# Summing while comparing: the digit comparison of an edge sort in the form with an accumulator output

## The chip, the cores and the metric

One core of a Trainium2 chip runs the whole kernel. The metric is the device time of one execution in microseconds (us); the kernel before takes 5880.95 us (median of three runs, 5880.04 to 5888.17).

## The reference

A two-layer graph network on 6250 nodes with 128 channels and 200000 edges, pre-norm with residuals. Cut to what matters:

```
h = relu(layernorm(x))
x = x + attention_layer(h, edges)     # alpha = leaky_relu(s_src[src] + s_dst[dst]), softmax over src, sum into dst
h = relu(layernorm(x))
x = x + message_layer(h, edges)       # msg = relu([h[src], h[dst], edge_attr] @ W1 + b1) @ W2 + b2, sum into src
```

The edges come sorted by `dst`. Both the softmax and the second sum go by `src`, so the kernel first brings the edges into the order of their `src`. What it computes in the changed stage is, for each edge, the slot at which its record (edge attributes, four attention scores, low part of `src`, both parts of `dst`) is put.

## The kernel before

The kernel runs in stages, one block of five engine queues after another: a preparation that counts, per group of 1024 edges, how many edges each node has; a short one that turns counts into base addresses; the sort (lines 508 to 694); a softmax over the sorted records; a weighted sum; the second layer's gather loop; the output product.

The sort runs over NG = 196 groups of 1024 edges (G = 8 columns of 128). For each group:

- The sync queue (SP) loads rows of digits, spread over partitions, two groups ahead at most (buffers by parity): `hx_row` (122 partitions by 1024, bf16), `low_row`, and `pre`, the counts in front of the group. A load waits for the semaphores of the comparison (`s_hx`), of ScalarE's first pass (`s_far`) and of the table (`s_tab`).
- VectorE, in `prepare` (line 608), compares each partition's row of digits with that partition's own digit, a column of one number: `hx` is 1 where they are equal. This is line 612, one instruction a group. It raises `s_hx`.
- ScalarE, in `lows`, makes the one-hot `low` in two passes (lines 558 and 560), each over 2048 elements.
- TensorE, in `matched`, multiplies `hx` by itself, so that equal digits within a column of 128 edges show as a sum (lines 662 and 666); in `looked` it looks up the table and the scores with `hx` and `low` (lines 676 to 679).
- ScalarE turns the matches into 0 and 1 (`equal`, line 571); in front of that, in the same queue, it waits until the slot of records four groups back has been scattered (`s_sc`), and starts the load of the edge attributes into it.
- VectorE, in `finish`, sums `equal` to `rank` (line 627, twice), reduces the looked-up banks (line 630, four times), adds the counts to the running table between the first two (line 618), copies the fields of the record (lines 637, 638 and 640) and writes `place` (line 641).
- GpSimd (POOL) starts eight indirect DMAs a group (line 594), one for each column of 128 records, as soon as `place` is there and the attributes have landed.

VectorE's order is `prepare` of group g + 1, then `finish` of group g, in one queue. Four slots of records (DEEP = 4) lie between VectorE and POOL.

Of the kernel before, what the change touches and what calls it, by code (L numbers as in the profile page):

```python
# [22 lines left out]
F32 = mybir.dt.float32  # L23
# [3 lines left out]
ALU = mybir.AluOpType  # L27
# [3 lines left out]
P = 128  # L31
# [6 lines left out]
NG = -(-EDGES // GE)  # L38
# [16 lines left out]
R_FINE, R_DST, R_END, ROWS = NB + 8, NB + 24, 2 * NB + 24, 6  # L55
# [26 lines left out]
def first(k, n=1):  # L82

    return isinstance(k, int) and k < n
# [20 lines left out]
def row(ap, *dims):  # L105
    return ap.unsqueeze(1).to_broadcast(list(dims))
# [6 lines left out]
def build(nc, x, src, dst, src_t, dst_t, ea, W, att, bias, W1, b1, W2, b2, out):  # L113
# [12 lines left out]
    with ExitStack() as top:  # L126
        def sb(name, shape, dt, ctx=top):
            return ctx.enter_context(nc.sbuf_tensor(name, shape, dt))

        def pb(name, ctx, dt=F32):  # L130
            return ctx.enter_context(nc.psum_tensor(name, [P, 2048 // (4 if dt == F32 else 2)], dt))

        def sem(name):
            return top.enter_context(nc.semaphore(name))
# [20 lines left out]
        with ExitStack() as edges:  # L155
# [8 lines left out]
            digit = sb("digit", [P, 1], F32, edges)  # L164
# [343 lines left out]
            with ExitStack() as ctx:  # L508
                NBANK, DEEP = G // 2, 4
                hx_row = sb("hx_row", [P, 2, GE], BF16, ctx)  # L510
                hx = sb("hx", [P, 2, GE], BF16, ctx)
# [7 lines left out]
                place = sb("place", [P, DEEP, G], I32, ctx)  # L519
                rec = sb("rec", [P, DEEP, G, REC], F32, ctx)  # L520
                minus_two = sb("minus_two", [P, 1], F32, ctx)
                minus_part = sb("minus_part", [P, 1], F32, ctx)
                rk = [pb(f"rk{k}", ctx) for k in range(2)]
                lk = [pb(f"lk{k}", ctx) for k in range(NBANK)]
# [3 lines left out]
                s_hx, s_low, s_tab = sem("digits_ready"), sem("low_onehot_ready"), sem("table_ready")  # L528
# [72 lines left out]
                @block.vector  # L601
                def _(v):
                    v.memset(minus_two[:, :], -2.0).then_inc(s_m2, 1)
                    v.tensor_scalar(minus_part[:, :], part[:, 0:1], -1.0, None, ALU.mult).then_inc(s_m2, 1)
                    v.tensor_copy(tab[:, 1, G - 1, :], base[:, :]).then_inc(s_m2, 1)
                    v.wait_ge(s_m2, 3)

                    def prepare(g, par):
                        v.wait_ge(s_ld[par], (g - par) * 56 + 112)
                        if not first(g, 2):  # L610
                            v.wait_ge(s_lk, (g - 1) * NBANK)
                        v.tensor_scalar(hx[0:R_END, par, :], hx_row[0:R_END, par, :], digit[0:R_END, 0:1], None, ALU.is_equal
                                        ).then_inc(s_hx, 1)

                    def table(g, par):
                        if not first(g):
                            v.wait_ge(s_tab, g)
                        v.tensor_tensor(tab[:, par, :, :], pre[:, par, :].rearrange("p (j a) -> p j a", j=G),
                                        row(tab[:, 1 - par, G - 1, :], P, G, NB), ALU.add).then_inc(s_tab, 1)

                    def finish(g, at, last=False):
                        par = at % 2
                        for k in range(2):
                            v.wait_ge(s_eq, g * 2 + (k + 1))
                            if k == 0 and not first(g, 2):
                                v.wait_ge(s_rec, g - 1)
                            v.tensor_reduce(rank[:, par, k * HG:(k + 1) * HG], equal[:, k, :, :], X, ALU.add).then_inc(s_rank, 1)  # L627
                        for b in range(NBANK):
                            v.wait_ge(s_lk, g * NBANK + (b + 1))
                            v.tensor_reduce(look[:, par, 2 * b:2 * b + 2, :].rearrange("p j f -> p (j f)"),  # L630
                                            lk[b][:, 0:2 * LK].rearrange("p (f a) -> p f a", a=NB), X, ALU.max).then_inc(s_red, 1)
                            if b == 0 and not last:
                                table(g + 1, 1 - par)
                        one = bass.ds(g, 1)
                        if not first(g, DEEP):
                            v.wait_ge(s_sc[at], (g - at) * (4 * G))
                        v.tensor_copy(rec[:, at, :, F_LOW:F_IDX], meta[:, one, :, :].rearrange("p o j f -> p (o j) f"))
                        v.tensor_copy(rec[:, at, :, F_IDX].bitcast(I32), dst_i[:, one, :].rearrange("p o j -> p (o j)"))
                        v.wait_ge(s_red, g * NBANK + NBANK)
                        v.tensor_copy(rec[:, at, :, F_SD:F_SD + HEADS], look[:, par, :, 1:HF])  # L640
                        v.tensor_tensor(place[:, at, :], look[:, par, :, 0], rank[:, par, :], ALU.add).then_inc(s_rec, 1)

                    prepare(0, 0)
                    table(0, 0)
                    for k in range(DEEP):
                        prepare(k + 1, (k + 1) % 2)
                        finish(k, k)
                    with v.Fori(1, NG // DEEP - 1) as i:
                        for k in range(DEEP):
                            prepare(i * DEEP + (k + 1), (k + 1) % 2)  # L650
                            finish(i * DEEP + k, k)
                    for k in range(DEEP):
                        if k < DEEP - 1:
                            prepare(NG - DEEP + k + 1, (k + 1) % 2)
                        finish(NG - DEEP + k, k, last=k == DEEP - 1)

                @block.tensor
# [636 lines left out]
        with ExitStack() as ctx:  # L1294
            DEEP = 2
# [87 lines left out]
```

## Time and profile before

| | us |
|---|---|
| median of three runs | 5880.95 |
| the profiled execution | 5881.77 |
| its span | 5880.0 |
| VectorE busy over the span | 3805.5 |
| POOL busy over the span | 3336.3 |
| POOL line 594, 1568 scatters, busy | 1517.8 |
| VectorE line 612, 196 comparisons, busy | 97.9 |

The sort lies between 423.0 us, where the first comparison starts, and 2432.5 us, where the last scatter starts. Times in rows are microseconds from the start of the span unless a column says ns.

### The profile page before, as it was taken

How to read it: one execution, taken by the hardware profiler on the slowest of the kernel's cores; microseconds unless marked ns; L12 is line 12 of the kernel's file. 1: busy time of each engine (PE TensorE's matmuls, PEld its weight loads, DVE VectorE, ACT ScalarE, POOL GpSimd, SP SyncE). 2: the span in 40 equal slices, each digit the busy share in tenths (PEclk: the TensorE clock that was granted, in tenths of full speed). 3: DMA queues.
4: the chain of work that ended last, by engine and by line, in shares of the span. 5: the costliest groups of instructions: out<-in, count | busy, mean ns of one | idle time of the engine just before them, and what ended most of it. 6: DMA issues, size and time to landing. Idle time of an engine off the chain costs nothing. (4 is left out here: it accounts for less than half of the span.)

```text
span 5880.0 us, 110731 instructions
## 1 busy us (share of the span) xinstructions
PE 4392.8 (75%) x23630; PEld 3470.2 (59%) x23827; DVE 3805.5 (65%) x7129; ACT 2408.9 (41%) x3697; POOL 3336.3 (57%) x3490
## 2 busy tenths in 40 slices
PE   3668777777777777202999947888888888888886
PEld 3556666666666666202888824666666666666665
DVE  7665444444444444188999856777777777777774
ACT  2435555555555545113666612333333333333332
POOL 1227777777777777700000004777777777777772
PEclk9988888888888888656999979999999999999998
DMA  9836555565555555990000044555555555555556
GB/s 256 339 96 154 139 141 140 141 141 140 142 138 141 142 142 140 60 54 0 0 0 0 6 112 129 139 137 140 140 139 139 140 139 139 137 142 139 139 137 96
DMA packets 1028261, 725.54 MB, mean 123 GB/s; under 512 B 763114, under 2 KB 845860, under 8 KB 1028108
## 3 DMA queue, kind: packets, MB, share of 16 engines
q1 hardware_dynamic: 685580, 387.14, 29.8%
q0 software_dynamic: 131616, 276.04, 17.3%
q10 hardware_dynamic: 211040, 62.08, 4.4%
q8 instruction: 9, 0.15, 0.0%
q14 instruction: 16, 0.13, 0.0%
HBM read 563.04 MB, written 161.88 MB: 123 GB/s over the span
## 5 line engine op out<-in xcount | busy, mean ns | idle before, releaser
L1140 POOL DMA_INDIRECT g_q<-q_d,g_rec x1664 | 1692.0, 1017 | 1612.2 <-DMA g_lrow<-low_row_d 1110.9
L594 POOL DMA_INDIRECT rec_d<-rec,place x1568 | 1517.8, 968 | 517.3 <-issue 515.4
L1257 PE MATMUL g_hp<-pw,g_mix 128*128 x3328 | 937.2, 404 | 299.8 <-DVE g_q L1166 267.3
L1221 ACT ACTIVATE g_hid<-g_q 128x512 f32<-128x512 f32 x832 | 523.7, 629 | 1508.1 <-DVE g_q L1166 1169.4
L1177 DVE TENSOR_TENSOR agg<-agg,g_ap 128x256 f32 x1664 | 697.6, 419 | 576.9 <-PE g_ap L1268 350.2
L679 PE MATMUL lk<-tab_sd,low 128*128 128x196 f32 x3136 | 1055.5, 424 | 0.0
L1257 PEld LDWEIGHTS g_hp<-pw,g_mix 128*128 128x128 f32 x3328 | 565.4, 189 | 665.5 <-issue 621.6
L627 DVE TENSOR_REDUCE rank<-equal 128x4 f32<-128x512 bf16 x392 | 262.1, 684 | 1006.2 <-ACT equal L571 980.7
L1268 PE MATMUL g_ap<-g_hid,g_oh 128*128 128x256 f32 x3328 | 878.4, 387 | 30.7 <-DVE agg L1177 11.4
L676 PE MATMUL lk<-mask,hx 122*128 122x245 bf16 x1568 | 481.7, 307 | 423.3 <-ACT low L560 423.3
L1268 PEld LDWEIGHTS g_ap<-g_hid,g_oh 128*128 128x128 f32 x3328 | 599.1, 190 | 181.8 <-issue 109.7
L954 PE MATMUL e_acc<-e_oh_w,e_oh_low 128*128 128x196 f32 x3328 | 596.2, 336 | 92.5 <-DVE e_oh_w L939 92.5
L571 ACT ACTIVATE equal<-rk,minus_two 128x512 bf16<-128x512 f32 x392 | 261.1, 685 | 946.2 <-DMA rec_d<-rec,place 584.0
L678 PEld LDWEIGHTS lk<-tab,low 128*128 128x128 f32 x3136 | 576.7, 229 | 112.5 <-issue 51.7
L954 PEld LDWEIGHTS e_acc<-e_oh_w,e_oh_low 128*128 128x128 f32 x3328 | 547.1, 190 | 141.3 <-DVE e_oh_w L939 141.3
L678 PE MATMUL lk<-tab,low 128*128 128x49 f32 x3136 | 582.4, 272 | 0.0
L679 PEld LDWEIGHTS lk<-tab_sd,low 128*128 128x128 f32 x3136 | 574.9, 229 | 0.0
L1166 DVE TENSOR_TENSOR g_q<-g_hp,g_q 128x512 f32<-128x512 f32 x832 | 569.0, 684 | 6.6 <-DMA g_q<-q_d,g_rec 3.9
L630 DVE TENSOR_REDUCE look<-lk 128x10 f32<-128x490 f32 x784 | 483.4, 658 | 0.0
L676 PEld LDWEIGHTS lk<-mask,hx 122*128 122x128 bf16 x1568 | 172.2, 110 | 456.5 <-DVE look L630 451.9
L558 ACT ACTIVATE low<-low_row,minus_part 128x2048 f32<-128x2048 bf16 x196 | 391.0, 1995 | 35.9 <-DMA pre_in<-pre_d 35.9
L560 ACT ACTIVATE low<-low,ones 128x2048 f32<-128x2048 f32 x196 | 392.3, 2002 | 6.4
(231 smaller groups left out, 4754.7 us busy)
## 6 DMA issues: line engine op xcount, KB each, us to landing
low_row<-rows_d SPq DMA_DIRECT2D x392, 256.0 KB
rec_d<-pad SPq DMA_DIRECT2D x64, 936.0 KB, 5.6
g_rec<-rec_d SPq DMA_DIRECT2D x208, 288.0 KB
rec<-in_ea ACTq DMA_DIRECT2D x196, 256.0 KB
hx_row<-rows_d SPq DMA_DIRECT2D x392, 98.0 KB
g_lrow<-low_row_d SPq DMA_DIRECT2D x208, 128.0 KB
g_q<-q_d,g_rec POOLq DMA_INDIRECT x1664, 2.8
rec_d<-rec,place POOLq DMA_INDIRECT x1568
```

The source lines that it names most:

```text
L594: pool.indirect_dma_start(rec_d, bass.IndirectOffsetOnAxis(ap=place[0:n, at, j:j + 1], axis=0), rec[0:n, at, j, :], None).then_inc(s_sc[at ...
L630: v.tensor_reduce(look[:, par, 2 * b:2 * b + 2, :].rearrange("p j f -> p (j f)"), lk[b][:, 0:2 * LK].rearrange("p (f a) -> p f a", a=NB), ...
L676: pe.matmul(to, hx[0:R_END, par, slots], mask[0:R_END, :], start=True, stop=False, skip_group_check=True)
L678: pe.matmul(to[:, 0:NB], low[:, par, 0, slots], of, start=False, stop=True, skip_group_check=True)
L679: mm = pe.matmul(to[:, NB:LK], low[:, par, 1, slots], tab_sd[:, :, :].rearrange("p h a -> p (h a)"), start=False, stop=True, skip_group_ch ...
L954: mm = pe.matmul(acc[:, 0:HEADS * NB], oh_low[:, par, j, :], oh_w[:, par, j, :, :].rearrange("p h a -> p (h a)"), start=first(g) and j == ...
L1140: pool.indirect_dma_start(qg[:, par, j, :], None, q_d, bass.IndirectOffsetOnAxis(ap=rec[:, par, j, F_IDX:F_IDX + 1].bitcast(I32), axis=0)) ...
L1166: v.tensor_tensor(qg[:, par, 2 * u:2 * u + 2, :], hp[u][:, :].rearrange("p (k f) -> p k f", k=2), qg[:, par, 2 * u:2 * u + 2, :], ALU.add) ...
L1177: v.tensor_tensor(to, to, ap[j // 2 % 2][:, j % 2 * HID:(j % 2 + 1) * HID], ALU.add).then_inc(s_agg, 1)
L1221: act.activation(hid[:, u, :, :], qg[:, par, 2 * u:2 * u + 2, :], ACT.Relu).then_inc(s_hid, 1)
L1257: mm = pe.matmul(hp[u][:, k * HID:(k + 1) * HID], mix[:, par, 2 * u + k, :], pw[:, bass.ds(b[k], 1), :].rearrange("p o f -> p (o f)"), sta ...
L1268: mm = pe.matmul(ap[u % 2][:, k * HID:(k + 1) * HID], oh[:, par, 2 * u + k, :], hid[:, u, k, :], start=True, stop=True)
```

## The change

The comparison on line 612 keeps its operands and its result `hx` and takes an accumulator output besides: over each partition's 1024 results it also forms the sum, and puts it into one column of a new tile `found` (128 by 4, 32-bit floats). The column is the group's number modulo four. Nothing reads `found`. All else stays.

```diff
+                found = sb("found", [P, DEEP], F32, ctx)
...
-                    def prepare(g, par):
+                    def prepare(g, par, at):
...
-                        v.tensor_scalar(hx[0:R_END, par, :], hx_row[0:R_END, par, :], digit[0:R_END, 0:1], None, ALU.is_equal
-                                        ).then_inc(s_hx, 1)
+                        v.tensor_scalar(hx[0:R_END, par, :], hx_row[0:R_END, par, :], digit[0:R_END, 0:1], None, ALU.is_equal, ALU.add,
+                                        accum_out=found[0:R_END, at:at + 1]).then_inc(s_hx, 1)
...
-                            prepare(i * DEEP + (k + 1), (k + 1) % 2)
+                            prepare(i * DEEP + (k + 1), (k + 1) % 2, (k + 1) % DEEP)
```

The other calls of `prepare` get the third argument in the same way.

## Rows read from the trace of the kernel before

**Rows 1.** Busy time by stretch: start:end, length, then each engine's busy time (instructions)
```profile
420.00:2434.00 2014.00, 1532.15 (x9604) 1297.36 (x9800) 956.74 (x2352) 1022.48 (x784) 1517.76 (x1568) 0.83 0.56 139
```

**Rows 2.** POOL by line: busy us, mean ns, idle us before and its releasers
```profile
L594 POOL DMA_INDIRECT rec_d<-rec,place x1568 | 1517.8, 968 | 517.3 <-issue 515.4 <-DVE place L641 1.5 <-DMA rec_d<-rec,place 0.3
```

**Rows 3.** Waits of POOL, 423 to 2560: us in total, times, longest us
```profile
POOL rec_d L594 <- DVE place L641: 1.5, 5, 0.3
```

**Rows 4.** The tile place: ns min/median/max, first and last start
```profile
L594 POOL DMA_INDIRECT rec_d<-rec,place x1568: 899/958/1358, 437.8 to 2432.5; - x196
L641 DVE TENSOR_TENSOR place<-look,rank x196: 150/159/266, 436.6 to 2401.2; 128x8 int32<-128x8 f32 x196
```

**Rows 5.** Instructions in order of time, 443 to 454: start, length, [idle before]
```profile
444.60 0.16 DVE L641 TENSOR_TENSOR place<-look,rank 128x8 int32<-128x8 f32 x1
444.67 0.48 DVE L612 TENSOR_SCALAR hx<-hx_row,digit 122x1024 bf16<-122x1024 bf16 x1
...
445.48 0.69 DVE L627 TENSOR_REDUCE rank<-equal 128x4 f32<-128x512 bf16 x1 [0.33 <-ACT equal L571]
...
448.91 1.99 ACT L558 ACTIVATE low<-low_row,minus_part 128x2048 f32<-128x2048 bf16 x1
449.04 0.69 DVE L627 TENSOR_REDUCE rank<-equal 128x4 f32<-128x512 bf16 x1 [2.88 <-ACT equal L571]
...
451.11 1.74 SPq L545 DMA_DIRECT2D hx_row<-rows_d  x4
...
452.66 0.20 DVE L641 TENSOR_TENSOR place<-look,rank 128x8 int32<-128x8 f32 x1
```

**Rows 6.** The same view, 422.5 to 438, the first group
```profile
422.97 0.48 DVE L612 TENSOR_SCALAR hx<-hx_row,digit 122x1024 bf16<-122x1024 bf16 x1 [7.32 <-DMA pre_in<-pre_d]
423.38 0.56 DVE L618 TENSOR_TENSOR tab<-pre_in,tab 128x392 f32<-128x392 f16 x1
423.92 0.63 PE L666 MATMUL rk<-hx 73*128 73x128 bf16 x4 [12.69 <-DVE hx L612]
...
425.81 0.48 DVE L612 TENSOR_SCALAR hx<-hx_row,digit 122x1024 bf16<-122x1024 bf16 x1 [1.88 <-DMA pre_in<-pre_d]
426.91 0.67 ACT L571 ACTIVATE equal<-rk,minus_two 128x512 bf16<-128x512 f32 x1
427.06 0.39 PE L676 MATMUL lk<-mask,hx 122*128 122x245 bf16 x1 [2.51 <-ACT low L560]
...
427.61 0.69 DVE L627 TENSOR_REDUCE rank<-equal 128x4 f32<-128x512 bf16 x1 [1.31 <-ACT equal L571]
...
437.77 1.17 POOL L594 DMA_INDIRECT rec_d<-rec,place  x1 [39.39 <-issue]
```

**Rows 7.** Line 612: ns min/median/max; who waited for it (us, times)
```profile
L612 DVE TENSOR_SCALAR hx<-hx_row,digit x196: 472/486/700, 423.0 to 2382.3; 122x1024 bf16<-122x1024 bf16 x196
...
  PE rk L666: 12.7, 1
```

**Rows 8.** VectorE by line, the whole span: busy us, mean ns | idle before
```profile
L627 DVE TENSOR_REDUCE rank<-equal 128x4 f32<-128x512 bf16 x392 | 262.1, 684 | 1006.2 <-ACT equal L571 980.7 <-issue 25.3
...
L358 DVE TENSOR_TENSOR oh_low<-low_src,iota_g 128x1024 bf16<-128x1024 bf16 x196 | 136.5, 696 | 81.5 <-PE hist L371 81.3
...
L802 DVE TENSOR_TENSOR_SCAN al<-fwd,hd 128x1664 f32<-128x1664 f32 x4 | 14.2, 3602 | 0.0
...
L347 DVE TENSOR_REDUCE st<-sq 128x49 f32<-128x6272 f32 x1 | 6.7, 6686 | 0.0
```

**Rows 9.** In order of time: a scatter that starts within line 612
```profile
611.03 0.49 DVE L612 TENSOR_SCALAR hx<-hx_row,digit 122x1024 bf16<-122x1024 bf16 x1 [0.31 <-issue]
...
611.13 1.22 POOL L594 DMA_INDIRECT rec_d<-rec,place  x1 [0.30 <-issue]
```

**Rows 10.** In order of time: a scatter that starts within line 618
```profile
1291.34 0.56 DVE L618 TENSOR_TENSOR tab<-pre_in,tab 128x392 f32<-128x392 f16 x1
1291.37 1.36 POOL L594 DMA_INDIRECT rec_d<-rec,place  x1 [0.30 <-issue]
```

More of the change, by code:

```diff
@@ L641, in finish @@
                         v.tensor_tensor(place[:, at, :], look[:, par, :, 0], rank[:, par, :], ALU.add).then_inc(s_rec, 1)
-                    prepare(0, 0)
+                    prepare(0, 0, 0)
                     table(0, 0)
                     for k in range(DEEP):
-                        prepare(k + 1, (k + 1) % 2)
+                        prepare(k + 1, (k + 1) % 2, (k + 1) % DEEP)
                         finish(k, k)
@@ L653, in _ @@
                         if k < DEEP - 1:
-                            prepare(NG - DEEP + k + 1, (k + 1) % 2)
+                            prepare(NG - DEEP + k + 1, (k + 1) % 2, (k + 1) % DEEP)
                         finish(NG - DEEP + k, k, last=k == DEEP - 1)
```

## Prediction

> **What bounds the kernel now.** I read the busy time by stretch first, then POOL's lines and waits, then the order of time inside the sort. In the sort, 420 to 2434 us, no engine is full by the busy times: TensorE 1532 of 2014 us, POOL 1518, ScalarE 1022, VectorE 957 [rows 1]. But POOL's figure leaves out what it spends between two scatters. A scatter takes 968 ns in the mean, and its idle time is put down almost wholly to "issue", that is to nothing that the profile shows [rows 2]: less the 39.39 us in front of the first scatter [rows 6], 517.3 leaves 478 us over 1567 gaps, or 0.305 us each. So POOL goes from scatter to scatter in 1.27 us, eight times a group, 10.2 us a group, and from the first start at 437.8 to the last at 2432.5 [rows 4] there are 1994.7 us for 1567 steps, which is 1.273 us each: no time is left over for anything else. POOL waited for `place` five times, never over 0.3 us, which is the gap that it has anyway [rows 3]. POOL's sequence of scatters is the path of this stage.
>
> VectorE, where the change is, runs ahead of it. The tightest place is the first groups, where the four slots of records are still free and nothing holds the other engines back: there `place` follows `place` in 452.66 - 444.60 = 8.06 us [rows 5], against POOL's 10.2. The lead grows by some 2 us a group until the slots are full; from then on ScalarE, which waits for a slot to be scattered, slows the rest to POOL's pace. At the end of the stage the last `place` starts at 2401.2; the last scatter starts at 2432.5 [rows 4], the first of its eight seven steps earlier, not later than 2424, so about 22 us lie between them.
>
> **The change part by part.** It removes 196 plain comparisons of 486 ns median [rows 7], and adds 196 of the form that sums. No DMA, no wait and no semaphore is added; nobody reads the sum. SP's loads, which wait for `s_hx` among others, are queued behind it as before.
>
> The price of the new form isn't in the trace. From below: a bf16 instruction of 1024 elements from two tensors takes 696 ns (line 358, [rows 8]), and a form that kept its present pace takes 486. At one element after the other: two reductions over 512 and 6272 elements take 684 and 6686 ns (lines 627 and 347, [rows 8]), a slope of 6002 / 5760 = 1.042 ns and 150 ns besides, so 1024 elements take 1.22 us. From above: a scan over 1664 elements, which carries a running value, takes 3602 ns (line 802, [rows 8]), 2.07 ns an element beyond the 150, so 1024 take 2.27 us. If the sum is written by an instruction of its own, that is a column out, near the 0.16 us of `place` [rows 4]. I take 1.22 + 0.16 = 1.38 us, since a sum along the row is what the reductions do; bounds 0.49 and 2.43. That is 0.90 us more a group, 196 x 0.90 = 176 us of VectorE's time in all (0 to 380).
>
> What of it is on the path: nothing. First, in VectorE's own queue behind it stands the first `rank` of the group, which comes 0.33 us after the comparison's end in the tight groups and waits for ScalarE; with 1.38 us it would start at 444.67 + 1.38 = 446.05 instead of 445.48 and end at 446.74. The second `rank` starts at 449.04 after 2.88 us of idle time, for `equal`, which ScalarE makes from TensorE's work [rows 5]. So the tight groups have 0.33 + 2.88 = 3.2 us of idle time to swallow 0.90, or 1.94 at the upper bound. Over all groups VectorE idles 980.7 us in front of `rank` for ScalarE [rows 8], 5.0 us a group. Second, TensorE needs the new `hx` only in the next group's products, and it waited for it once in the whole sort, 12.7 us at the very start [rows 7]. Third, SP's load of the next rows starts at 451.11, right behind ScalarE's first pass, which ends at 450.90 [rows 5]; the comparison had ended at 445.15, 6 us before.
>
> The start is the one place where a delay could reach POOL. The first comparison would end at 422.97 + 1.38 = 424.35, the table behind it at 424.9; TensorE's matches, now at 423.92 and 0.63 us long, would be there at about 425.5, and ScalarE turns them at 426.91, after its own two passes. The look-up that needs the table starts at 427.06. The second comparison, which waits for a DMA until 425.81, would end at 427.19, and `rank` starts at 427.61 [rows 6]. Every term is hidden; even with 2.43 us only that `rank` would move, by 1 us or so, and the second `rank` of that group waits for ScalarE again. The first scatter stays at 437.77.
>
> A gain is possible where a VectorE instruction now holds up a scatter. The scatter that started at 611.13, 0.10 us into a comparison, took 1.22 instead of 0.96 us [rows 9]; one at 1291.37, just within the table's addition, took 1.36 [rows 10]. I went through the whole stage: 80 scatters start within a comparison, and only three of them are over 0.99 us (1.22, 1.12, 1.03); together 0.5 us. All hold-ups of every kind are worth 968 - 958 (mean less median, [rows 2, 4]) = 10 ns x 1568 = 16 us, nearly all at the table's addition, which stays. So the change gives back 0.5 us at most of its own.
>
> The Trainium skill ("SBUF — State Buffer", section "Who interferes with whom") says that VectorE's two-port modes and GpSimd shut each other out for a whole instruction, and that the accumulator form of `tensor_scalar` never enters such a mode. By that rule the form should lose its pace but free POOL; the trace agrees only weakly that the plain form shuts POOL out, with those three scatters of 80. The time by it is that of the last rival below.
>
> The sum: 5881.77 us for the profiled execution (span 5880.0 and 1.8 around it), + 0 - 0.5 = 5881.3. It lies 0.8 us over the median of 5880.95, whose runs spread from 5880.04 to 5888.17; I forecast 5881.
>
> **The rivals.**
>
> *The new form holds POOL up* (slower). The table's addition, two inputs, 0.56 us, delays a scatter that starts inside it by up to 1.358 - 0.958 = 0.40 us [rows 4, 10]. With a window h and steps of 1.27 us the mean delay is h x h / 2.54 a group: 0.063 us for h = 0.40, 12.3 us over 196 groups, which fits the 16 us found. If the summing form held POOL in the same way, h would be 1.22 - 0.16 = 1.06 us, 0.44 us a group, 87 us: 5968; at two elements a step, 0.70 us, h = 0.54 and 22 us: 5903. It decides from about 0.4 us of hold on. For it: the form is new here. Against it: it still reads one tensor and a column, and the reduction on line 627 too reads one tensor and goes element by element, 392 times at 684 ns [rows 8], and the scatters' median beside it stays at 958 [rows 4].
>
> *The longer instruction comes onto the path* (slower): 176 us, 6057. It would need POOL to wait for `place`, so the lead of 22 us would have to go; with 3.2 us of cover in the tightest group it can't.
>
> *The form costs nothing at all* (it keeps its pace and the sum comes beside it): 5881 too, told from my forecast only by line 612's own duration.
>
> *The hold-ups go* (faster). If the plain comparison held every scatter that starts inside it, h would be 0.49 - 0.16 = 0.33 us, 0.043 us a group and 8.4 us in all to be freed: 5873. If through a shift in phase all scatters ran at 958 ns, 16 us go: 5865. For it, the three scatters of 80; against it, the other 77, and that the addition on line 618, where most of the loss lies, comes after the second `rank`, which the comparison does not move. The rule of the Trainium skill cited above is this rival's first form.
>
> **How the numbers follow.** No change, with hidden cost of whichever size: 0.89 (of it 0.08 for the form that keeps its pace). POOL held up: 0.06; onto the path: 0.01. The hold-ups go: 0.04. A difference under 0.2%, 11.8 us, can't be told from none here. So faster 0.04, same 0.89, slower 0.07. The range reaches down to near the freed POOL and up to where the cheap end of the held POOL comes near: 5866 to 5897.
>
> **What would show it.** Line 612 at 1.1 to 1.4 us instead of 0.49 (a column written beside it or not); VectorE's busy time up by 120 to 180 us; the idle time in front of `rank` down by as much; the scatters still at 958 ns in the median, the first start at 437.8 and the last near 2432. It is wrong if the scatters' mean goes over 0.98 us, if POOL's waits for `place` exceed a few us, or if the stage ends over 12 us earlier or later.

## The result and the profile after

The changed kernel takes 5893.76 us (median of 20 runs, 5884.64 to 5897.94) against 5882.27 us of the kernel before (20 runs, 5876.18 to 5891.12): ratio 1.0015, 95% interval [1.0009, 1.0021]. Its profiled execution takes 5886.05 us, 4.3 more than that of the kernel before. The time is inside the range and the change is under the 0.2% that the prediction took as none, but it isn't nothing: the interval lies clear of 1.

The changed kernel's busy time in the sort, by stretch:

```profile
420.00:2434.00 2014.00, 1529.60 (x9604) 1294.76 (x9800) 1111.08 (x2548) 1022.15 (x784) 1515.53 (x1568) 0.83 0.56 139
```

VectorE by line in the sort (busy us, mean ns | idle before):

```profile
L628 DVE TENSOR_REDUCE rank<-equal 128x4 f32<-128x512 bf16 x392 | 261.8, 684 | 848.5 <-ACT equal L572 841.8 <-issue 6.7
L613 DVE TENSOR_SCALAR_CACHE_REDUCE hx<-hx_row,digit 122x1024 bf16<-122x1024 bf16 x196 | 250.2, 1276 | 23.4 <-issue 14.5 <-DMA pre_in<-pre_d 8.9
L613 DVE DVE_READ_ACCUMULATOR hx<-hx_row,digit 122x1 f32 x196 | 16.0, 82 | 0.0
```

The tile `place` (ns min/median/max, first and last start):

```profile
L595 POOL DMA_INDIRECT rec_d<-rec,place x1568: 900/962/1362, 438.0 to 2429.9; - x196
L642 DVE TENSOR_TENSOR place<-look,rank x196: 151/161/254, 436.8 to 2398.5; 128x8 int32<-128x8 f32 x196
```

Line 612 is 613 now, and two instructions: the comparison with the sum, 1.276 us, and a read of the accumulator, 0.082 us. VectorE's busy time in the sort is up by 1111.08 - 956.74 = 154 us [rows 1], and its idle time in front of `rank` is down by 1006.2 - 848.5 = 158 us [rows 8]. POOL's first scatter starts at 438.0 against 437.8 and its last at 2429.9 against 2432.5 [rows 4]: the stage that the change touches is 2.8 us shorter. So the loss is somewhere else. From the last scatter to the first sum of the second layer's gather loop the changed kernel takes 0.6 us more; the gather loop's own sums (line 1177 before, 1178 after), in both kernels, before first:

```profile
L1177 DVE TENSOR_TENSOR agg<-agg,g_ap x1664: 406/420/423, 3601.3 to 5821.6; 128x256 f32 x185
...
  PE g_ap L1268: 350.2, 442
  issue: 211.7, 391
```

```profile
L1178 DVE TENSOR_TENSOR agg<-agg,g_ap x1664: 405/421/423, 3599.3 to 5825.7; 128x256 f32 x185
...
  PE g_ap L1269: 448.0, 572
  issue: 121.2, 261
```

From first to last they take 2220.3 us before and 2226.4 after, 6.1 us more, in a loop whose code is the same in both. The indented rows say what VectorE's idle time in front of them was put down to: 98 us more waiting for TensorE, some 90 us less for nothing that the profile shows.

What moved is seen in the order of time. One iteration of the loop (two groups of 1024 edges, 143 instructions on VectorE), before and after, VectorE only:

```profile
4489.30 0.69 DVE L1166 TENSOR_TENSOR g_q<-g_hp,g_q 128x512 f32<-128x512 f32 x1
4490.90 0.42 DVE L1177 TENSOR_TENSOR agg<-agg,g_ap 128x256 f32 x1 [0.92 <-PE g_ap L1268]
...
4492.17 0.68 DVE L1166 TENSOR_TENSOR g_q<-g_hp,g_q 128x512 f32<-128x512 f32 x1
4493.43 0.42 DVE L1177 TENSOR_TENSOR agg<-agg,g_ap 128x256 f32 x1 [0.57 <-issue]
```

```profile
4490.08 0.68 DVE L1167 TENSOR_TENSOR g_q<-g_hp,g_q 128x512 f32<-128x512 f32 x1
4491.80 0.42 DVE L1178 TENSOR_TENSOR agg<-agg,g_ap 128x256 f32 x1 [1.04 <-issue]
...
4493.07 0.68 DVE L1167 TENSOR_TENSOR g_q<-g_hp,g_q 128x512 f32<-128x512 f32 x1
4494.21 0.42 DVE L1178 TENSOR_TENSOR agg<-agg,g_ap 128x256 f32 x1 [0.46 <-issue]
```

Before, the second pair is the slow one (1.26 us from start to start); after, it is 1.14, and the first has gone from 1.60 to 1.72. A delay of some 0.12 us has gone to an earlier place. With the register, branch and wait instructions of VectorE's program included, it can be put on one step. The table has the median over 101 iterations, from the start of an instruction to the start of the next, in ns; a loop's steps are counted from its branch:

```
step of the loop   before  changed  shift12  sum5  shift128  sum_pad116
50th                   73      200      200    73        73          73
62nd                  287      162      164   164       268         268
82nd                  347      348      348   453       347         347
added in front          0       12       12   108       128         128
```

(The last four columns are experiments below.) The slow step moves towards the loop's beginning by as many steps as instructions were added to VectorE's program in front of the loop, and comes in again from its end, 128 steps on: 62 - 12 = 50, 62 - 108 + 128 = 82, 62 - 128 + 128 = 62. The change adds one accumulator read at each of the twelve places where `prepare` stands in the program.

### The profile page after: what moved, and what is told of

It reads as the page before. It is cut to its first block and busy times, and to the rows that moved or that the text cites. A ratio compares the mean times of both kernels' runs of the same rounds, so it can differ in the third digit from the quotient of the medians.

```text
span 5884.0 us, 110927 instructions
## 1 busy us (share of the span) xinstructions
PE 4405.1 (75%) x23630; PEld 3474.0 (59%) x23827; DVE 3960.4 (67%) x7325; ACT 2410.1 (41%) x3697; POOL 3340.4 (57%) x3490
## 5 line engine op out<-in xcount | busy, mean ns | idle before, releaser
L628 DVE TENSOR_REDUCE rank<-equal 128x4 f32<-128x512 bf16 x392 | 261.8, 684 | 848.5 <-ACT equal L572 841.8
```

## The experiments

The main theory is that the sum's cost is hidden, as predicted, and that the loss is the slow step's new place. The rivals: the form itself costs in the sort; or it is nothing but scatter between runs. The first four expectations were written before the slow step was found: what they call the theory is a hidden cost and no loss, their rival 1 is later code that is shifted, of which the slow step is the closer account, and their rival 2 is the form. Kernels that were measured together share one chip and the runs of the kernel before.

**The change once more**

> The changed kernel once more, beside the kernel before on one chip. Theory (hidden cost): the sort itself is paced by POOL's scatters, and line 613 at 1.28 + 0.08 us adds nothing; if the 0.15% seen over 20 runs is a matter of where and when the runs were made, the ratio here is 1.000 within 0.001. Rival 1 (shifted code): the twelve added accumulator reads in VectorE's program move all its later code, and the second layer's gather loop goes some 6 us slower; ratio 1.0010 to 1.0020. Rival 2 (the form): the summing form itself costs some 9 us in the sort; the last scatter then starts 9 us later than before.

Ratio 1.0016 [1.0007, 1.0025] (5890.01 against 5877.75 us). The sort's scatters run from 435.2 to 2424.8, 1989.6 us against 1994.7 [rows 4], and the gather loop's sums from 3593.0 to 5821.2, 2228.2 against 2220.3. So it's no scatter between runs, and it isn't in the sort: rival 2 falls.

**The plain comparison twice**

```diff
+                        v.tensor_scalar(spare[0:R_END, par, :], hx_row[0:R_END, par, :], digit[0:R_END, 0:1], None, ALU.is_equal)
                         v.tensor_scalar(hx[0:R_END, par, :], hx_row[0:R_END, par, :], digit[0:R_END, 0:1], None, ALU.is_equal
                                         ).then_inc(s_hx, 1)
```

> The plain comparison twice a group, once into a spare tile that nobody reads: the same number of added instructions as the change (twelve in the program, 196 run), 0.49 us more a group, and no summing form. Theory (hidden cost): 1.000 within 0.001. Rival 1 (shifted code): 1.0010 to 1.0020, as the change, with the loss in the gather loop and not in the sort. Rival 2 (the form): no loss, 1.000.

Ratio 1.0037 [1.0024, 1.0051], above what every theory gave. Rival 1 is borne out as far as it goes (sums from 3607.3 to 5834.3, 2227.0 us, 6.7 more). Most of the rest is in the sort, which is 9.5 us longer (first to last scatter 2004.2 us):

```profile
L595 POOL DMA_INDIRECT rec_d<-rec,place x1568 | 1527.3, 974 | 518.0 <-issue 516.5 <-DVE place L643 1.2 <-DMA rec_d<-rec,place 0.3
```

The scatters take 974 ns in the mean against 968 [rows 2], 9.5 us in all, and POOL waits no longer than before. Of the 111 scatters that start within one of the two comparisons, 57 are held (over 0.99 us), by 12.7 us together; with one comparison it was 3 of 80. The plain form does hold POOL, and two in a row do it far more than twice as much. The trace says why. A scatter that is held takes what is left of the comparison and 0.83 us more, so it loses something when more than some 0.13 us of the comparison are left (0.96 less 0.83). Here is one that starts 0.15 us into the second comparison, and below it one that starts 0.17 us into the changed kernel's summing form and loses nothing:

```profile
1061.98 0.61 DVE L613 TENSOR_SCALAR spare<-hx_row,digit 122x1024 bf16<-122x1024 bf16 x1 [0.28 <-issue]
1062.52 0.47 DVE L614 TENSOR_SCALAR hx<-hx_row,digit 122x1024 bf16<-122x1024 bf16 x1
...
1062.67 1.14 POOL L595 DMA_INDIRECT rec_d<-rec,place  x1 [0.31 <-issue]
```

```profile
1791.19 1.28 DVE L613 TENSOR_SCALAR_CACHE_REDUCE hx<-hx_row,digit 122x1024 bf16<-122x1024 bf16 x1 [0.34 <-issue]
1791.36 0.96 POOL L595 DMA_INDIRECT rec_d<-rec,place  x1 [0.30 <-issue]
```

In the kernel before, 77 of the 80 scatters start in the first 0.06 us of the comparison (18, and there it is the comparison that takes some hundredths of a microsecond longer) or in its last 0.16 us (59, with little left to wait for); the three between are all held. With two comparisons in a row 43 start further inside, 38 of them in the second after the first has ended, and all 43 are held. So it's the place at which the scatters happen to start that makes one plain comparison cheap here.

**Twelve instructions, and the plain comparison**

```diff
                         finish(NG - DEEP + k, k, last=k == DEEP - 1)
+                    for k in range(12):
+                        v.memset(found[:, k:k + 1], 0.0)
```

> The plain comparison as before, and twelve memsets of one column on VectorE behind the last group of the sort, where it idles some 30 us: later code is moved by twelve instructions, the sort is as before. Theory (hidden cost): 1.000 within 0.001. Rival 1 (shifted code): 1.0010 to 1.0020, with the loss in the gather loop. Rival 2 (the form): 1.000.

Ratio 1.0017 [1.0008, 1.0026]: the whole loss of the change, without the summing form and with the sort as it was (first to last scatter 435.0 to 2430.3, 1995.3 us). The sums take 2225.5 us, and the slow step is the 50th, as in the changed kernel:

```profile
L1180 DVE TENSOR_TENSOR agg<-agg,g_ap x1664: 405/421/423, 3596.8 to 5822.3; 128x256 f32 x185
```

This is rival 1, shown: instructions added in front are enough for the loss.

**The sum five times**

```diff
+                        for c in range(1, 5):
+                            v.tensor_scalar(spare[0:R_END, c - 1, par, :], hx_row[0:R_END, par, :], digit[0:R_END, 0:1], None,
+                                            ALU.is_equal, ALU.add, accum_out=found[0:R_END, c * DEEP + at:c * DEEP + at + 1])
```

> The summing form five times a group, four of them into spare tiles that nobody reads: 5 x 1.36 = 6.8 us a group for 0.49. Theory (POOL paces, VectorE has 3.2 us of cover in a loop that takes 8.06 us when nothing holds it): the loop becomes 8.06 + 6.3 - 3.2 = 11.2 us against POOL's 10.2, so VectorE's chain takes over and the kernel is 1.0 x 196 = 200 us slower, about 6080 us; POOL then waits for place in nearly every group. Rival (every microsecond of the comparison counts): 196 x 6.3 = 1235 us, 7115 us. Rival (POOL paces whatever VectorE does): 5882 us.

5940.69 us, 1.0105 [1.0086, 1.0123]: 63 us lost instead of 200, 45 of them in the sort, and POOL waits for `place` in 77 groups instead of nearly all. The gather loop, with the slow step at the 82nd place, takes 2229.1 us, 8.7 more than before. VectorE's rows of this kernel in the sort:

```profile
1411.67 1.27 DVE L617 TENSOR_SCALAR_CACHE_REDUCE hx<-hx_row,digit 122x1024 bf16<-122x1024 bf16 x1
1412.87 0.08 DVE L617 DVE_READ_ACCUMULATOR hx<-hx_row,digit 122x1 f32 x1
1412.87 1.27 DVE L632 TENSOR_REDUCE rank<-equal 128x4 f32<-128x512 bf16 x2
...
1417.08 0.16 DVE L646 TENSOR_TENSOR place<-look,rank 128x8 int32<-128x8 f32 x1
1417.19 1.28 DVE L615 TENSOR_SCALAR_CACHE_REDUCE spare<-hx_row,digit 122x1024 bf16<-122x1024 bf16 x1
```

The form takes 1.27 us, but the next instruction starts 1.20 us after it, and the accumulator read delays nothing: `rank` starts with it. In the queue the form costs 1.20 us, not the 1.36 of the expectation, and the plain one 0.41 (422.97 to 423.38, [rows 6]). VectorE has no gap left here: 5 x 1.20 us and 4.3 for the rest (1412.87 to 1417.19) make 10.3 us a group, a little over POOL's 10.2.

**The change and 116 instructions, 128 in all**

The same memsets as above, 116 of them, in the changed kernel.

> The change, and 116 memsets of one column on VectorE behind the last group of the sort, where it idles: with the twelve accumulator reads that makes 128 added instructions in front of the gather loop. In the traces of the runs so far one step of VectorE's gather loop (143 instructions) takes 126 ns more than its like: the 62nd in the kernel before, the 50th with 12 instructions added in front, the 82nd with 108 added (the sum five times: 62 - 108 + 128). Theory (a place in the program every 128 instructions costs VectorE some 126 ns, and its position in the loop decides): with 128 added it is back at the 62nd, the gather loop is back at 2220 us, the sort some 5 us shorter through the scatters that the plain form held, and the kernel some 5 us faster than before: ratio 0.9985 to 0.9998. Rival (more instructions in front cost, whatever their number): the gather loop 6 to 9 us longer or more, ratio 1.001 or over.

Ratio 0.9996 [0.9987, 1.0005]; the slow step is the 62nd again, the sums take 2218.0 us, and the scatters run from 435.0 to 2427.2, 1992.2 us:

```profile
L1181 DVE TENSOR_TENSOR agg<-agg,g_ap x1664: 408/421/423, 3596.1 to 5814.1; 128x256 f32 x185
```

The loss is gone with 116 more instructions in the program; the rival falls. The gain of 5 us is not shown by the times.

**128 instructions, and the plain comparison**

> The plain comparison as before, and 128 memsets of one column at the same place. Theory (position every 128 instructions): as the kernel before, ratio 1.000 within 0.0007, the slow step at the 62nd instruction of the loop. Rival (more instructions in front cost): as the twelve memsets or worse, 1.0017 or over.

Ratio 0.9998 [0.9989, 1.0007], the slow step the 62nd, sums from 3608.3 to 5824.8, 2216.5 us. As the theory has it.

**The change and 12 instructions, 24 in all**

> The change and twelve memsets, 24 added instructions in all: the slow step moves to the 38th instruction of the gather loop, while VectorE is busy with a half of the one-hot for 0.49 us and before a wait. Theory (position decides): the 126 ns are hidden there, the gather loop is at 2220 us or below, and the ratio is 0.997 to 0.9998 with the sort's 5 us. Rival (more instructions in front cost): ratio over 1.001, and worse than the twelve alone.

Ratio 0.9994 [0.9985, 1.0003]; the sums take 2222.4 us, 2 more than before, where the theory gave 2220 or less, and 3 to 6 less than with the step at the 50th place; none of the three steps above is slow. Its ratio is the lowest of the summing kernels, but can't be told from the kernel before, nor from the run with 128.

**The sum six times**

> The summing form six times a group. In the run with five, the forms follow each other in 1.20 us from start to start, not 1.36, and the rest of VectorE's chain takes 4.27 us a group without a gap. Theory (VectorE's chain is then the path of the sort): 6 x 1.20 + 4.27 = 11.47 us a group against POOL's 10.17, so the sort takes 196 x 11.47 = 2248 us from the first to the last place, some 250 us more than before, and the kernel about 6140 us. Rival (the loop of the engines without hindrance, 8.06 + 6.95 - 3.2 = 11.8 us): 6205 us.

One run, 6166.89 us: between the two figures. POOL waits for `place` in nearly every group now (in the row: us, times, longest us), so VectorE's chain is the path:

```profile
POOL rec_d L596 <- DVE place L646: 315.5, 178, 2.1
```

VectorE itself idles some 28 us in the 2300 of the sort. The 132 added instructions try the rule of the slow step once more: it gives the 58th place, and the trace has the 57th step at 215 ns for 109. The order of starts is not quite that of the program: between iterations it differs by a place or two. The gather loop's sums take 2217.9 us.

**The comparison with two tensor inputs**

```diff
-                        v.tensor_scalar(hx[0:R_END, par, :], hx_row[0:R_END, par, :], digit[0:R_END, 0:1], None, ALU.is_equal
-                                        ).then_inc(s_hx, 1)
+                        v.tensor_tensor(hx[0:R_END, par, :], hx_row[0:R_END, par, :], digit[0:R_END, 0:1].to_broadcast([R_END, GE]),
+                                        ALU.is_equal).then_inc(s_hx, 1)
```

> The comparison as a form with two tensor inputs, the second one the digit's column read again for each element: about as long as the summing form (1.2 us at one element a step), no accumulator, no instruction added to the program. Theory (a form with two inputs holds a scatter that starts inside it, as the table's addition does, and the summing form does not): h = 1.06 us, 0.44 us a group, scatters at 1.02 us in the mean, the sort some 87 us longer, the kernel about 5965 us, ratio 1.014. Rival (the length alone matters, or nothing): as the change without its twelve instructions, ratio 0.999 to 1.000, scatters at 0.965.

Ratio 1.0164 [1.0145, 1.0182], 5968.32 us. Its rows for the comparison and for POOL:

```profile
L612 DVE TENSOR_TENSOR hx<-hx_row,digit x196: 1210/1225/1300, 417.0 to 2476.1; 122x1024 bf16<-122x1024 bf16 x196
```

```profile
L594 POOL DMA_INDIRECT rec_d<-rec,place x1568 | 1619.2, 1033 | 516.2 <-issue 514.7 <-DVE place L641 1.2 <-DMA rec_d<-rec,place 0.3
```

The form is as long as the summing one, and POOL waits for `place` no more; but the scatters take 1033 ns instead of 968, 101 us in all, and the time is up by 97. The prediction priced a form that holds POOL at 87 us. (Its 5968 us is met to the digit by chance: the kernel before takes 5871.72 us beside this run.) All 152 scatters that start further inside this comparison are held, each for what is left of it and 0.83 us, as behind the plain form. The summing form of the same length costs POOL nothing, so the length isn't what matters.

The gather loop's sums take 2220.4 us here, with the sort 100 us longer and no instruction added: the loop does not feel when the sort ends. By the place of the slow step, the four profiles that have it at the 62nd take 2216.5 to 2220.4 us there, and the four that have it at the 50th 2225.5 to 2228.2.

**The change and 30 instructions, 42 in all**

> The change with 30 memsets behind the sort, 42 added instructions: the slow step goes from the 62nd to the 20th instruction of the gather loop, right behind the issue of a half of the one-hot, which VectorE works at for 0.49 us. Theory (position decides, and work in progress covers it): the gather loop within 3 us of 2220, the sort 5 us shorter, ratio 0.998 to 1.000. Rival (12 to 108 added instructions cost whatever the place): 1.001 to 1.002.

Ratio 1.0001 [0.9992, 1.0010]; the gather loop's sums take 2219.5 us, as the theory has it. The sort is no shorter here than before: in this profile the table's addition happened to hold scatters by 12.8 us, against 9 to 11 in four of the other five with the sum, and the scatters' median is 962 ns against 958.

**The change and 71 instructions, 83 in all**

> The change with 71 memsets, 83 added instructions: the slow step at 62 - 83 + 128 = the 107th, behind the issue of another half of the one-hot. Theory (position decides, covered by work in progress): as with 42, ratio 0.998 to 1.000. Rival: 1.001 to 1.002.

Ratio 1.0016 [1.0007, 1.0026]: a miss of the forecast. The gather loop is as short as said (sums from 3601.2 to 5817.2, 2216.0 us), but another loop has lost 11.7 us, that of the weighted sum with 17 instructions on VectorE. The rows of one of its lines, before and in this kernel:

```profile
L934 DVE TENSOR_TENSOR e_oh_high<-s_high_dst,iota_b x208: 556/566/569, 2747.9 to 3370.1; 128x392 f32<-128x392 bf16 x104
...
  PE e_acc L954: 36.4, 103
```

```profile
L938 DVE TENSOR_TENSOR e_oh_high<-s_high_dst,iota_b x208: 558/566/569, 2740.2 to 3374.1; 128x392 f32<-128x392 bf16 x104
...
  PE e_acc L958: 48.5, 103
```

Its eleventh step takes 214 ns instead of 104 in the median (104 to 110 in all others): the slow step lies inside this short loop now, where in all other kernels it lay outside. Some 0.11 us in each of 102 iterations makes 11.2 of the 11.7 us, so nothing hides it there. That fits the theory, but was read after the fact: the forecast had considered one loop only.

## Why the prediction came out right, and where it didn't

- **POOL paces the sort, and VectorE's cost is hidden.** Right, and shown from both sides: 154 us more work in the change leave the stage 2.8 us shorter; with five sums a group VectorE's chain just reaches POOL's pace, and with six it is the path.
- **The price of the form**, 1.38 us, bounds 0.49 to 2.43. Measured 1.28 and 0.08. But I added durations where starts count: in the queue it is 1.20 us, 0.79 more than the plain form and not 0.90. Hidden here, this error made the loss forecast for five sums some three times too large.
- **"The start is the one place where a delay could reach POOL": hidden.** Right: 438.0 instead of 437.8.
- **"So the change gives back 0.5 us at most of its own."** Mis-sized, since I had counted only scatters that start within a comparison. A scatter already under way can be held too when a comparison starts: 172 were under way in the kernel before, and lost 2.2 us together. In the three profiles with the plain form once, both kinds make some 3 us; in the six with one sum, under 1. From first to last scatter, ends included, the plain ones take 1996.6 us in the mean (1995.6 to 1998.1), the summing ones 1993.2 (1990.5 to 1996.5). So the sort gains some 2 to 4 us, by means whose single profiles overlap. The rest of what the scatters lose, 9 to 14 us, is at the table's addition in both, as predicted.
- **The rule on who shuts POOL out.** The Trainium skill ("SBUF — State Buffer", "Who interferes with whom") counts two-port forms, which `tensor_scalar` can enter, as shutting GpSimd out, and the accumulator form of `tensor_scalar` as not. Forms with two inputs in SBUF contend, by the same section, with GpSimd instructions that read SBUF; it also tells of a probe in which `tensor_tensor` did not stall DMA. The trace agrees on the sum (965 to 969 ns a scatter with 194 to 197 starting within it, and at most 0.3 us lost on them). On the two inputs it agrees that they contend, and not with the probe (1033 ns a scatter). On the plain form the prediction read its trace wrongly when it said that it "agrees only weakly": of the scatters that start after the first 0.085 us and before the last 0.165 us of a plain comparison, 60 of 61 are held in the four kernels that have it, once or twice. The other 77 of the prediction's 80 start where little or nothing is left to hold, so they say nothing against the rule. Its price for that rival, 8.4 us, had the starts spread evenly; that they are not, and that so little could be given back, was luck.
- **"No DMA, no wait and no semaphore is added", and a sum that puts every stage behind the sort at nothing.** This step failed, though the time stayed in the range: the gather loop takes 6.1 us more in the profile. I priced the accumulator read as a step in its queue and not as an instruction in the program. No rival named it, so it is luck that the loss was too small to leave the range. With the sort some 2 to 4 us shorter, it made a kernel slower by 0.15% out of one that would be level, as the run with the sum and 128 added instructions is.
- **A difference under 0.2% can't be told from none.** Twenty runs each could.

What stays open: the profiled executions show 5 to 8 us of loss in the gather loop with 12 added instructions, while the times differ by 9 to 12 us; no run of these kernels that took as long as their median left a trace. What makes VectorE pause every 128 instructions of its program was not tried either, only that it does, where, and what it costs. And why the scatters start so often in the first or last few hundredths of a microsecond of a plain comparison is not known.

## What to carry to other kernels

Find what paces a stage, and how far ahead of it the changed engine is; work that grows inside that lead costs nothing, and the lead is read from the last write before the pacing engine's last start. Then look outside the stage: instructions added to an engine's program move all its later loops, and the kernel lost up to 0.2% by that here, so a difference of that size is put to a test with the same number of harmless instructions before the form is blamed or praised.

## What the runs showed of the hardware

- VectorE takes 104 to 127 ns longer for one step in every 128 instructions of its program, at each of the five places where a trace shows it; in the gather loop (143 instructions) it comes in each iteration, and by its place the loop's sums take 2216 to 2229 us; in a loop of 17 it is mostly absent, and costs 12 us when it is there.
- The form that sums takes 1.276 us for 1024 bf16 elements a partition where the plain one takes 0.486, and its accumulator read (0.082 us) doesn't delay the next instruction, which starts 1.20 us after the form.
- A scatter that starts well inside a plain comparison or one with two tensor inputs ends 0.83 us after the comparison does (0.96 us after its own start without): up to 2.09 us behind two inputs. Behind a summing form of the same length as the latter at most 0.3 us were lost by some 195 scatters.
